# A search for routing thresholds with its operands in another order, and four pieces of work at other places

## The chip, the cores and the metric

The kernel runs on one core of a Trainium2 chip. The metric is the device time of one launch in microseconds; three launches of the kernel before gave 239.91, 240.69 and 241.59.

## The reference

Two layers run over 4 x 512 tokens of width 128. Each has a cross attention to 32 context rows for each batch, and a feed-forward block. Layer 0's block lets each of 8 experts choose its 256 best tokens:

```python
x = x + _L0_xattn_ref(_layernorm(x), ctx_1024, ...)   # 16 heads, rotary
x = x + _L0_ffn_ref(_layernorm(x), Wr, br, W_up, ...)
x = x + _L1_xattn_ref(_layernorm(x), ctx_1024, ...)   # 8 heads, rotary
x = x + _L1_ffn_ref(_layernorm(x), W1, b1, W2, b2)    # 8 linear pairs
# inside _L0_ffn_ref
Sm = softmax(xf @ Wr + br)               # (2048, 8)
G_t, idx_t = top_k(Sm.T, 2048 // 8)      # each expert's 256 best tokens
mid = silu(tokens @ Wu + bu)             # tokens = xf[idx]
out = mid @ W_down + b_down
y = zeros.at[idx].add(G * out)
```

## The kernel before

The program is written out by hand, engine by engine, with semaphores; no scheduler moves anything. Each engine runs its own list in order, so the order of the work is the order of the code. Tokens lie as 16 tiles of 128; tile after tile is normalised, transposed and projected.

First attention: batch by batch, with TensorE (`pe_attention`), ScalarE (`act_attention`) and VectorE (`dve_attention`) handing tiles on to each other. At its end TensorE does `pe_values` of the last batch, `pe_project_out` of batch 2 (L575), `pe_spread` (L528), the transposes of batch 1 (L440), a first `combined` product (L1289) and `pe_project_out` of batch 3. VectorE does `invert` (L757), `residual` of batch 2 (L769 and the moments), `scale`, `residual` of batch 3.

The threshold search: `weight` holds the softmax of each token for each expert (128 partitions x 16 tiles x 8 experts). Ten steps find each expert's 256th largest value, three bits of its float32 pattern in each. A step writes 8 trial values for each expert (`cand`: the `base` found so far, OR the step's bits, L1149), compares all tokens with 7 of them on VectorE (`above`, L1155, in two halves of 8 tiles), counts the ones on TensorE with a matrix of ones (16 matmuls of 56 columns, L1342, bank 2), keeps the trials that at least 256 tokens reach (`found`, L1163) and takes their largest as the next base (L1166). The four "upper" steps work on the high 16 bits as bfloat16, the six "wide" steps on float32. `cand` and `hit` are laid out expert by expert, `p e k`, for the wide steps; in the comparison the expert runs innermost, so that the trial operand steps by 8 words. The upper steps' tiles are stored trial by trial, but L1149 and L1163 walk through them expert by expert.

Between the counts TensorE has other work: `bias_rows` (L1325) after steps 0 and 1, `combined` (L1289) after 2 to 4, `bias_everywhere` (L1334) after 5 and 6, `keep_clock` (L582: six matmuls whose results are not used) after 7 and 8. VectorE does `dve_rotate_keys` for the second attention (L412 to L415) inside step 0, `dve_values` (L428) in step 1, `bias_sum` (L1129) in steps 7 and 8. GpSimd meanwhile spreads the rotated keys into block form (`keys`, L433, eight instructions), then builds `c_one`, the diagonal of bias rows, from ScalarE's copy `c_raw` (L1038, then L894). After the search VectorE makes `picks` (L1171), positions and one-hot codes, and `slot_token` (L1212); GpSimd's gathers (L928) wait for that and feed the experts.

Of the kernel before, what the change touches and what calls it, by code (L numbers as in the profile page):

```python
# [8 lines left out]
B, SEQ, D = 4, 512, 128  # L9
KV = 32  # L10
P = 128
N_TOK = B * SEQ
TILES = N_TOK // P
# [13 lines left out]
STEPS = 10  # L27
UPPER_STEPS = 4
CANDS = (1 << BITS) - 1
# [51 lines left out]
def build(nc, ins, out):  # L81
    with ExitStack() as ctx:
# [3 lines left out]
        def sem(name):  # L86
            return ctx.enter_context(nc.semaphore(name))
# [24 lines left out]
        def k32(name):  # L112
            return c32[:, C32[name][0]:C32[name][1]]
# [59 lines left out]
        c_raw = recip[:, 0:2 * D]  # L173
# [23 lines left out]
        hit_hi = [halves(hit[1][:, :, :], BF16)[:, i, :, :] for i in range(2)]  # L197

# [29 lines left out]
        class Attention:  # L228
# [58 lines left out]
        c_psum, c_raw_ready, c_one_ready, cb_psum, c21_ready = (  # L287
            sem("c_psum"), sem("c_raw_ready"), sem("c_one_ready"), sem("cb_psum"), sem("c21_ready"))
# [4 lines left out]
        stored = sem("stored")  # L293

# [289 lines left out]
        def pe_attention(pe, L, n, aside):  # L584
# [63 lines left out]
            pe_values(pe, L, B - 1)  # L648
            pe_project_out(pe, L, B - 2)
# [58 lines left out]
        def dve_attention(dve, chain, L, n, resid, early):  # L708
# [73 lines left out]
            for b in range(B):  # L782
                if b >= 1 and few(L, b - 1):
                    scale(b - 1)
                if b + 1 < B:
                    maximum(b + 1)
                if 1 <= b < B - 1:
                    residual(b - 1)
                if b + 2 < B:
                    query(b + 2)  # L790
                if few(L, b):
                    invert(b)
                else:
                    normalise(b)
            residual(B - 2)
# [75 lines left out]
        def _(pool):  # L871
# [18 lines left out]
            def bias_diagonal():  # L890

                pool.wait_ge(c_raw_ready, 1)
                for half in range(2):
                    P_.tensor_tensor(c_one[:, 4 * half:4 * half + 4, :],  # L894
                                     c_raw[:, half * D:(half + 1) * D][:, None, :].to_broadcast([P, 4, D]),
                                     k32("crow")[:, 4 * half:4 * half + 4][:, :, None].to_broadcast([P, 4, D]),
                                     ALU.mult).then_inc(c_one_ready, 1)

# [92 lines left out]
        def _(act):  # L991
# [46 lines left out]
            nc.scalar.activation(c_raw[:, :], bank[7][:, 0:2 * D], ACT.Copy).then_inc(c_raw_ready, 1)  # L1038
# [36 lines left out]
        def _(dve):  # L1075
# [58 lines left out]
            between = {0: lambda: dve_rotate_keys(dve, chain, att[1]), 1: lambda: dve_values(dve, att[1]),  # L1134
                       7: lambda: bias_sum(0), 8: lambda: bias_sum(1)}
            for s in range(STEPS):
# [3 lines left out]
                                                               (cand, hit, weight, I32, F32))  # L1140
                after = hit_hi if s + 1 < UPPER_STEPS else hit
                base = found[s % 2][:, :, 0:1]
                step_bits = (kbits[:, s * 8:(s + 1) * 8].bitcast(I16)[:, 1:16:2] if upper else
                             kbits[:, s * 8:(s + 1) * 8])[:, None, :].to_broadcast([P, EXPERTS, 8])
                if s == 0:
                    chain.step(V.tensor_copy(tried[:, :, :], step_bits))
# [6 lines left out]
                for h in range(2):  # L1153
                    half = slice(h * TILES // 2, (h + 1) * TILES // 2)
                    V.tensor_tensor(above[:, :, half, :],  # L1155
                                    tokens[:, None, half, :].to_broadcast([P, CANDS, TILES // 2, EXPERTS]),
                                    cf[:, :, None, :].to_broadcast([P, CANDS, TILES // 2, EXPERTS]),
                                    ALU.is_ge).then_inc(above_ready, 1)
# [3 lines left out]
                cnt = bank[2][:, 0:CANDS * EXPERTS].rearrange("p (k e) -> p e k", k=CANDS)  # L1162
                chain.step(V.scalar_tensor_tensor(found[s % 2][:, :, 1:8], cnt, float(CAP), tried[:, :, 1:8].bitcast(value_type),  # L1163
# [6 lines left out]
            limit = hit[STEPS % 2][:, :, 0:1].rearrange("p e o -> p o e").to_broadcast([P, TILES, EXPERTS])  # L1170
# [100 lines left out]
        def _(pe):  # L1271
# [44 lines left out]
            pe_project_keys(pe, att[1])  # L1316
# [13 lines left out]
            def bias_everywhere(half):  # L1330

                pe.wait_ge(w21_ready, GEMMS)
                pe.wait_ge(c_one_ready, half + 1)
# [40 lines left out]
            pe.wait_ge(c_raw_ready, 1)  # L1374
# [194 lines left out]
```

## Time and profile before

| what | us |
|---|---|
| median of three launches | 240.69 |
| profiled launch | 242.09 |
| its span, first to last instruction | 240.3 |
| VectorE busy, of the span | 144.2 (60%) |
| TensorE matmuls busy, of the span | 179.8 (75%) |
| GpSimd busy, of the span | 103.6 (43%) |
| mean granted TensorE clock, of full speed | 0.900 |

The profiled launch took 1.8 us more than its span. Shares of busy time are averages over stages with different limits; a stage is read from the engine that the next stage waits for. In a timeline row, the bracket at the end says how long the engine sat idle and what released it.

### The profile page before, as it was taken

To read this page: it belongs to the slowest core of one execution; us is meant where nothing else is said; L and a number is where in the kernel's file an instruction comes from. 1 tells how busy PE (TensorE), PEld (TensorE's weight loads), DVE (VectorE), ACT (ScalarE), POOL (GpSimd) and SP (SyncE) were. 2 spreads that over 40 slices of the span, in tenths; PEclk is the share of its full clock that TensorE was granted. 3 is DMA by queue.
4 is the path that set the end of the run, shared out by engine and by line. 5 is a ranking of instruction groups with operands and counts; after the bars stand their busy time and mean duration, and the time that the engine had idled before them with its cause. 6 is when DMAs were issued, how large, how long until landed. Compare 5 with 4: busy or idle time off the path is not lost.

```text
span 240.3 us, 3240 instructions
## 1 busy us (share of the span) xinstructions
PE 179.8 (75%) x1172; PEld 115.0 (48%) x1172; DVE 144.2 (60%) x373; ACT 63.6 (26%) x144; POOL 103.6 (43%) x143
## 2 busy tenths in 40 slices
PE   4879899999897576868679099290018798999971
PEld 4754335353784564324338089290016343655661
DVE  0776799996562977888400121124358968666675
ACT  2311523335242012000014044140002233454250
POOL 3191997505140740000277647768304145083372
PEclk9997999999999977699799979857558999999997
DMA  6999999811011100000022111256960000000013
GB/s 170 391 388 429 413 386 309 271 44 46 3 46 44 14 1 0 0 3 0 0 58 61 45 34 45 43 153 146 232 243 4 0 1 3 0 0 3 0 44 131
DMA packets 19694, 25.25 MB, mean 105 GB/s; under 512 B 3936, under 2 KB 15840, under 8 KB 18912
## 3 DMA queue, kind: packets, MB, share of 16 engines
q1 hardware_dynamic: 17184, 22.09, 25.8%
q0 software_dynamic: 1920, 2.16, 5.2%
q10 hardware_dynamic: 576, 0.80, 1.0%
q8 instruction: 9, 0.15, 0.2%
q14 instruction: 5, 0.04, 0.1%
HBM read 17.65 MB, written 7.41 MB: 104 GB/s over the span
## 4 chain that ended last, share of the span: by engine, by line
PE 31%; issue 22%; POOL 20%; DVE 15%; DMA 7%; ACT 4%; ACTq 0%; DVEq 0%; POOLq 0%
POOL y L941 9%; PE bank L505 8%; POOL w L928 6%; PE bank L566 4%; PE bank L468 3%; PE bank L575 3%; DMA ctx_rows<-in_ctx 2%; DMA y<-xn_t,slot_token 2%; DVE stats L802 2%; PE bank L482 2%; PE bank L1289 2%; PE bank L440 2%; DVE m_max L735 2%; PE bank L512 2%; PE bank L528 2%
## 5 line engine op out<-in xcount | busy, mean ns | idle before, releaser
L928 POOL DMA_INDIRECT w<-dispatch_rows,slot_token x16 | 15.5, 968 | 35.9 <-DVE slot_token L1212 31.4
L1218 DVE TENSOR_SCALAR xn_t<-bank,w 128x128 f32<-128x128 f32 x16 | 4.9, 346 | 40.2 <-PE bank L1412 29.2
L941 POOL DMA_INDIRECT y<-xn_t,slot_token x16 | 22.1, 1383 | 10.0 <-DVE xn_t L1218 5.9
L505 PE MATMUL bank<-q_t,k_bd 128*128 128x512 f32 x48 | 26.1, 635 | 0.0
L1275 PE MATMUL bank<-zero 128*128 128x128 f32 x40 | 8.8, 405 | 19.2 <-DMA x_add<-y 16.3
L1402 PE MATMUL bank<-rows_t,w_up 128*128 128x256 f32 x48 | 14.8, 454 | 10.9 <-issue 5.7
L843 POOL TENSOR_SCALAR ln_v<-moments 128x4 f32<-128x4 f32 x10 | 2.0, 195 | 47.3 <-DVE moments L805 47.2
L468 PE MATMUL bank<-xn_t,w_att 128*128 128x512 f32 x32 | 16.3, 623 | 1.7 <-ACT xn_t L658 1.5
L1275 PEld LDWEIGHTS bank<-zero 128*128 128x128 f32 x40 | 8.3, 313 | 19.3 <-issue 16.5
L690 ACT ACTIVATE probs<-bank 128x512 f32<-128x512 f32 x24 | 14.0, 595 | 10.8 <-PE bank L512 10.8
L1046 ACT ACTIVATE rows_t<-bank 128x256 f32<-128x256 f32 x8 | 3.1, 383 | 51.1 <-PE bank L1392 35.6
L735 DVE TENSOR_REDUCE m_max<-bank 128x16 f32<-128x512 f32 x24 | 15.0, 682 | 2.3 <-PE bank L482 2.1
L1402 PEld LDWEIGHTS bank<-rows_t,w_up 128*128 128x128 f32 x48 | 10.1, 225 | 13.1 <-issue 5.9
L1342 PE MATMUL bank<-above,csm 128*128 128x56 bf16 x160 | 8.3, 200 | 10.1 <-DVE above L1155 10.1
L582 PE MATMUL bank<-csm 128*128 128x512 f16 x58 | 14.8, 406 | 0.0
L1342 PEld LDWEIGHTS bank<-above,csm 128*128 128x128 f16 x160 | 6.2, 104 | 16.5 <-DVE above L1155 16.4
L658 ACT ACTIVATE xn_t<-bank 128x512 f32<-128x512 f32 x16 | 9.5, 594 | 15.6 <-PE bank L440 15.4
L815 ACT ACTIVATE ln_s<-moments,eps 128x4 f32<-128x4 f32 x16 | 4.7, 296 | 33.1 <-DVE moments L805 33.0
L1412 PE MATMUL bank<-w_down,hidden 128*128 128x128 f32 x96 | 13.5, 299 | 0.0
L482 PE MATMUL bank<-k_bdr,q_tr 128*128 128x512 f32 (+1 forms) x32 | 11.1, 418 | 3.0 <-ACT q_tr L667 2.3
L1412 PEld LDWEIGHTS bank<-w_down,hidden 128*128 128x128 f32 x96 | 13.2, 217 | 0.2
L440 PE MATMUL bank<-c,xn 128*128 128x128 f32 x64 | 11.0, 290 | 1.5 <-DVE xn L834 0.8
(154 smaller groups left out, 390.8 us busy)
## 6 DMA issues: line engine op xcount, KB each, us to landing
y<-zero SPq DMA_DIRECT2D x4, 1024.0 KB, 17.3
w2t<-in_w2t SPq DMA_DIRECT2D x1, 2048.0 KB, 13.5
w<-in_w SPq DMA_DIRECT2D x1, 2048.0 KB, 17.9
w_down<-in_w_down SPq DMA_DIRECT2D x1, 1536.0 KB, 23.4
x_in<-in_x SPq DMA_DIRECT2D x4, 256.0 KB, 6.9
dispatch_rows<-xn SPq DMA_DIRECT2D x4, 256.0 KB, 2.4
x_in<-y SPq DMA_DIRECT2D x1, 1024.0 KB
xn<-y SPq DMA_DIRECT2D x1, 1024.0 KB, 4.9
```

Source lines behind the costliest of these rows:

```text
L440: last = nc.tensor.transpose(dst[:, j * P:(j + 1) * P], xn[:, TPB * b + j, :], k32("ident"))
L468: return nc.tensor.matmul(dst[:, :], w_att[L.a][:, (W_Q, W_QS)[i], :], rhs, start=True, stop=True)
L482: last = nc.tensor.matmul(dst[:, k * width:(k + 1) * width], q_tr[b % 2][:, j * P:(j + 1) * P], k_bdr[:, b, 0:width], start=True, stop=True)
L505: nc.tensor.matmul(score_bank[v % 2][:, :], k_bd[:, b, g * P:(g + 1) * P], q_t[b % 2][:, :], start=True, stop=False)
L582: nc.tensor.matmul(dst[:, :], ksm("ones"), ksm("neg0"), start=True, stop=True)
L735: nc.vector.tensor_reduce(m_max[:, i * per:(i + 1) * per, 0:L.heads], ring[u % 3][:, :].rearrange("p (j h k) -> p j h k", j=per, h=L.heads ...
L928: P_.indirect_dma_start(rows[:, c, :], None, dispatch, bass.IndirectOffsetOnAxis(ap=slot_token[:, c:c + 1].bitcast(U32), axis=0)).then_inc ...
L941: P_.indirect_dma_start(y[e % Y_BUFFERS], bass.IndirectOffsetOnAxis(ap=slot_token[:, c:c + 1].bitcast(U32), axis=0), expert_out[:, e, h, : ...
L1275: nc.tensor.matmul(TX[:, 0:P], zero[:, :], zero[:, :], start=True, stop=True)
L1342: last = nc.tensor.matmul(bank[2][:, 0:CANDS * EXPERTS], ksm("ones"), above[:, :, t, :], start=(t == 0), stop=(t == TILES - 1))
L1402: last = nc.tensor.matmul(pair[f // 2][:, (f % 2) * CAP:(f % 2 + 1) * CAP], w_up[:, e // 2, f, :], rows_t[e % 2][:, :], start=True, stop=True)
L1412: last = nc.tensor.matmul(bank[6 + e % 2][:, h * D:(h + 1) * D], hidden[e % 2][:, f, h * P:(h + 1) * P], w_down[:, e, f, :], start=(f == 0 ...
```

## The change

Wide steps: `cand` and `hit` are seen trial by trial (`cand_w`, `hit_w`: trial outermost, expert innermost), and every instruction of a step now walks trial by trial, the upper ones too. Only the reduction L1166 still reads expert by expert, which is now a step of 8 elements in the wide steps. The wide comparison is cut into 10 and 6 tiles instead of 8 and 8 (`counted_parts`); the upper one stays at 8 and 8.

Second attention's keys: TensorE's `pe_project_keys(att[1])` and VectorE's `dve_rotate_keys(att[1])` move to the end of the first attention; GpSimd's `keys(att[1])` waits for the first attention's scores and VectorE's last normalised tiles instead of a rotation in step 0.

Bias diagonal: ScalarE writes `c_one` itself, eight copies of 128 x 128 out of PSUM, each with a column of `crow` as its scale; `c_raw` and GpSimd's two products go.

```diff
+FIRST_WIDE = 10
...
+        by_candidate = lambda words: words.rearrange("p e k -> p (e k)").rearrange("p (k e) -> p e k", e=EXPERTS)
+        cand_w = by_candidate(cand[:, :, :])
+        hit_w = [by_candidate(hit[i][:, :, :]) for i in range(2)]
...
+        def counted_parts(s):
+            cut = TILES // 2 if s < UPPER_STEPS else FIRST_WIDE
+            return slice(0, cut), slice(cut, TILES)
...
             pe_values(pe, L, B - 1)
+            if L.a == 0:
+                pe_project_keys(pe, att[1])
             pe_project_out(pe, L, B - 2)
...
+            if L.a == 0:
+                dve.wait_ge(L.k_bd_pool, 2 * B - 1)
+                dve_rotate_keys(dve, chain, att[1])
             residual(B - 2)
...
+            pool.wait_ge(att[0].scores_ready, B * att[0].hg)
+            pool.wait_ge(xn_dve[1], TPB)
             keys(att[1])
-            bias_diagonal()
...
-            nc.scalar.activation(c_raw[:, :], bank[7][:, 0:2 * D], ACT.Copy).then_inc(c_raw_ready, 1)
+            for g in range(GEMMS):
+                half = g // 4
+                nc.scalar.activation(c_one[:, g, :], bank[7][:, half * D:(half + 1) * D], ACT.Copy,
+                                     scale=k32("crow")[:, g:g + 1]).then_inc(c_one_ready, 1)
...
-            between = {0: lambda: dve_rotate_keys(dve, chain, att[1]), 1: lambda: dve_values(dve, att[1]),
+            between = {1: lambda: dve_values(dve, att[1]),
...
-                             kbits[:, s * 8:(s + 1) * 8])[:, None, :].to_broadcast([P, EXPERTS, 8])
+                             kbits[:, s * 8:(s + 1) * 8])[:, :, None].to_broadcast([P, 8, EXPERTS])
+                tried_k = tried.rearrange("p e k -> p k e")
...
-                    chain.step(V.tensor_tensor(tried[:, :, :], base.bitcast(bits_type).to_broadcast([P, EXPERTS, 8]), step_bits,
-                                               ALU.bitwise_or))
+                    chain.step(V.tensor_tensor(tried_k, base.bitcast(bits_type).rearrange("p e o -> p o e")
+                                               .to_broadcast([P, 8, EXPERTS]), step_bits, ALU.bitwise_or))
...
-                cf = tried[:, :, 1:8].bitcast(value_type).rearrange("p e k -> p k e")
+                cf = tried_k[:, 1:8, :].bitcast(value_type)
+                for part in counted_parts(s):
...
-                cnt = bank[2][:, 0:CANDS * EXPERTS].rearrange("p (k e) -> p e k", k=CANDS)
+                cnt = bank[2][:, 0:CANDS * EXPERTS].rearrange("p (k e) -> p k e", k=CANDS)
...
             last.then_inc(logit_psum, 1)
-            pe_project_keys(pe, att[1])
             pe_project_values(pe, att[1])
...
-                    if t % (TILES // 2) == 0:
-                        pe.wait_ge(above_ready, 2 * s + 1 + t // (TILES // 2))
+                    for i, part in enumerate(counted_parts(s)):
+                        if t == part.start:
+                            pe.wait_ge(above_ready, 2 * s + 1 + i)
```

Where instructions move. TensorE at the end of the first attention, before; `probs` are the attention weights, `recip_few` the inverted sums, and `w` with `w2t` are the operands of `combined`:

```order
L566 MATMUL bank<-probs,v_bd 32x512 x4
L557 MATMUL bank<-probs,csum 32x128 x16
L575 MATMUL bank<-w_att,att_t 128x128 x4
L528 MATMUL bank<-recip_few,csum 128x128 x4
L440 MATMUL bank<-c,xn 128x128 x4
L1289 MATMUL bank<-w2t,w 128x128 x4
L575 MATMUL bank<-w_att,att_t 128x128 x4
```

and now:

```order
L573 MATMUL bank<-probs,v_bd 32x512 x4
L564 MATMUL bank<-probs,csum 32x128 x16
L395 MATMUL bank<-ctx_t,w_att 128x128
L396 MATMUL bank<-ctx_t,w_att 128x128
L582 MATMUL bank<-w_att,att_t 128x128 x4
L535 MATMUL bank<-recip_few,csum 128x128 x4
L447 MATMUL bank<-c,xn 128x128 x4
L1297 MATMUL bank<-w2t,w 128x128 x4
L582 MATMUL bank<-w_att,att_t 128x128 x4
```

The two key projections (L395, L396) stand in front of the projection of batch 2, and with it of everything down to the router. VectorE at the same place, before; L757 is the inversion, L769 the residual of batch 2:

```order
L757 RECIPROCAL recip_few<-bank 128x128
L769 TENSOR_TENSOR x_mid<-bank,x_add 128x512
L802 BN_STATS stats<-x_mid 128x6 x4
L805 BN_AGGR moments<-stats 128x2 x4
L761 TENSOR_TENSOR att_t<-bank,recip 128x512
L769 TENSOR_TENSOR x_mid<-bank,x_add 128x512
```

and now:

```order
L766 RECIPROCAL recip_few<-bank 128x128
L419 TENSOR_TENSOR k_a<-bank,rope 128x128
L420 TENSOR_TENSOR k_b<-bank,rope 128x128
L422 TENSOR_TENSOR k_rot<-k_a,k_b 128x128
L778 TENSOR_TENSOR x_mid<-bank,x_add 128x512
L814 BN_STATS stats<-x_mid 128x6 x4
L817 BN_AGGR moments<-stats 128x2 x4
L770 TENSOR_TENSOR att_t<-bank,recip 128x512
L778 TENSOR_TENSOR x_mid<-bank,x_add 128x512
```

The three rotation instructions (L419 to L422) stand between the inversion and the residual of batch 2. VectorE at the search's first step, before:

```order
L1146 COPY cand<-kbits 128x8x8
L1147 MEMSET hit 128x4
L1155 TENSOR_TENSOR above<-pos_h,cand 128x7x64 x2
L412 TENSOR_TENSOR k_a<-bank,rope 128x128
L413 TENSOR_TENSOR k_b<-bank,rope 128x128
L415 TENSOR_TENSOR k_rot<-k_a,k_b 128x128
L1163 SCALAR_TENSOR_TENSOR hit<-bank,cand 128x8x7
L1166 TENSOR_REDUCE hit<-hit 128x8
```

and now:

```order
L1154 COPY cand<-kbits 128x64
L1155 MEMSET hit 128x4
L1163 TENSOR_TENSOR above<-pos_h,cand 128x7x64 x2
L1171 SCALAR_TENSOR_TENSOR hit<-bank,cand 128x56
L1174 TENSOR_REDUCE hit<-hit 128x8
L1157 TENSOR_TENSOR cand<-hit,kbits 128x64
```

The rotation is gone from between the comparison and the reading of the counts, and the small instructions walk 56 or 64 elements in one run.

## Rows read from the trace of the kernel before

**Rows 1.** The page's costliest groups: busy, mean ns, then idle time and its releaser.
```profile
L928 POOL DMA_INDIRECT w<-dispatch_rows,slot_token x16 | 15.5, 968 | 35.9 <-DVE slot_token L1212 31.4
```

**Rows 2.** Timeline of VectorE in the search: start us, us, instruction, idle before it.
```profile
80.43 0.90 DVE L1149 TENSOR_TENSOR cand<-hit,kbits 128x64 int16<-128x64 int16 x1
...
89.50 0.22 DVE L1149 TENSOR_TENSOR cand<-hit,kbits 128x64 int32<-128x64 int32 x1
...
89.75 1.84 DVE L1155 TENSOR_TENSOR above<-weight,cand 128x448 bf16<-128x448 f32 x2
...
92.07 0.21 DVE L1163 SCALAR_TENSOR_TENSOR hit<-bank,cand 128x56 f32<-128x56 f32 x1 [0.48 <-PE bank L1342]
...
92.57 0.23 DVE L1149 TENSOR_TENSOR cand<-hit,kbits 128x64 int32<-128x64 int32 x1
...
108.39 0.39 DVE L1171 TENSOR_TENSOR picks<-weight,hit 128x128 bf16<-128x128 f32 x1
```

**Rows 3.** Groups by shape in the search, 77.9 to 108.7 us.
```profile
L1155 DVE TENSOR_TENSOR above<-weight,cand 128x448 bf16<-128x448 f32 x12 | 11.0, 961 | 0.2
...
L1325 PE MATMUL bank<-w2t,b1c 128*32 128x128 f32 x64 | 2.8, 334 | 0.0
...
L433 POOL TENSOR_TENSOR k_bdr<-k_rot,c 128x256 fp32r<-128x256 f32 x4 | 2.6, 650 | 11.1 <-DVE k_rot L415 11.1
...
L1149 DVE TENSOR_TENSOR cand<-hit,kbits 128x64 int16<-128x64 int16 x3 | 2.3, 778 | 0.1
...
L1163 DVE SCALAR_TENSOR_TENSOR hit<-bank,cand 128x56 bf16<-128x56 f32 x4 | 1.6, 405 | 1.2 <-PE bank L1342 1.2
...
L1129 DVE TENSOR_TENSOR c<-bank,b2b 128x512 f32<-128x512 f32 x2 | 1.4, 682 | 0.0
...
L1166 DVE TENSOR_REDUCE hit<-hit 128x8 f32<-128x64 f32 x6 | 1.3, 222 | 0.2
...
L1163 DVE SCALAR_TENSOR_TENSOR hit<-bank,cand 128x56 f32<-128x56 f32 x6 | 1.3, 211 | 2.3 <-PE bank L1342 2.3
...
L1166 DVE TENSOR_REDUCE hit<-hit 128x8 bf16<-128x64 bf16 x3 | 0.8, 268 | 0.1
```

**Rows 4.** Single lines of code: duration ns min/median/max, first and last start.
```profile
L743 DVE TENSOR_TENSOR m_hl<-m_max,m_hl x8: 192/210/949, 20.5 to 217.2; 128x64 bf16<-128x64 f32 x4, 128x32 bf16<-128x32 f32 x4
...
L1185 DVE TENSOR_TENSOR pos_a<-pos_a,pos_b x1: 291/291/291, 111.1 to 111.1; 128x128 f32<-128x128 f32 x1
...
L1231 DVE TENSOR_TENSOR x_in<-x_in,x_add x2: 683/687/691, 179.0 to 183.3; 128x512 f32<-128x512 f32 x2
...
L1155 DVE TENSOR_TENSOR above<-pos_h,cand x8: 377/392/798, 78.3 to 87.9; 128x448 bf16<-128x448 bf16 x8
...
L1023 ACT ACTIVATE w<-bank x8: 277/277/277, 66.2 to 93.0; 128x128 f32<-128x128 f32 x8
```

**Rows 5.** Timeline of TensorE's matmuls in the search.
```profile
98.36 2.04 PE L1334 MATMUL bank<-q_ab,c 128*128 128x512 f32 x2
...
104.58 1.46 PE L582 MATMUL bank<-csm 128*128 128x512 f16 x6
...
107.47 0.38 PE L1342 MATMUL bank<-above,csm 128*128 128x56 bf16 x8 [0.49 <-DVE above L1155]
```

**Rows 6.** Stretches: length; busy PE, PEld, DVE, ACT, POOL; granted clock; DMA; GB/s.
```profile
95.80:99.10 3.30, 2.97 (x19) 1.26 (x18) 2.52 (x6) 0.00 (x0) 0.00 (x0) 0.50 0.00 0
...
140.00:150.00 10.00, 10.00 (x67) 9.08 (x66) 1.83 (x6) 4.38 (x12) 5.96 (x7) 0.94 0.14 38
```

**Rows 7.** Timeline of all engines at the first attention's end.
```profile
61.50 0.97 PEld L575 LDWEIGHTS bank<-w_att,att_t 128*128 128x128 f32 x8 [0.20 <-issue]
...
65.05 1.13 PE L1289 MATMUL bank<-w2t,w 128*128 128x128 f32 x8 [0.83 <-ACT xn_t L658]
...
67.11 0.69 DVE L769 TENSOR_TENSOR x_mid<-bank,x_add 128x512 f32<-128x512 f32 x1 [1.82 <-PE bank L575]
...
75.92 0.29 DVE L1109 TENSOR_REDUCE l_max<-bank 128x16 f32<-128x128 f32 x1 [4.49 <-PE bank L1314]
```

More of the change, by code:

```diff
@@ L286, in build @@
         x2_ready = sem("x2_ready")
-        c_psum, c_raw_ready, c_one_ready, cb_psum, c21_ready = (
-            sem("c_psum"), sem("c_raw_ready"), sem("c_one_ready"), sem("cb_psum"), sem("c21_ready"))
+        c_psum, c_one_ready, cb_psum, c21_ready = (
+            sem("c_psum"), sem("c_one_ready"), sem("cb_psum"), sem("c21_ready"))
         w21_psum, w21_ready = sem("w21_psum"), sem("w21_ready")
@@ L888, in keys @@
                         spread_keys(P_, L, b, dst).then_inc(L.k_bd_pool, 1)
[L890 to L897, printed above, removed]
             pool.wait_ge(xn_dve[0], TPB)
@@ L1139, in _ @@
                 tried, found, tokens, bits_type, value_type = ((cand_hi, hit_hi, weight_hi, I16, BF16) if upper else
-                                                               (cand, hit, weight, I32, F32))
-                after = hit_hi if s + 1 < UPPER_STEPS else hit
+                                                               (cand_w, hit_w, weight, I32, F32))
+                after = hit_hi if s + 1 < UPPER_STEPS else hit_w
                 base = found[s % 2][:, :, 0:1]
                 step_bits = (kbits[:, s * 8:(s + 1) * 8].bitcast(I16)[:, 1:16:2] if upper else
-                             kbits[:, s * 8:(s + 1) * 8])[:, None, :].to_broadcast([P, EXPERTS, 8])
+                             kbits[:, s * 8:(s + 1) * 8])[:, :, None].to_broadcast([P, 8, EXPERTS])
@@ L1145, in _ @@
+                tried_k = tried.rearrange("p e k -> p k e")
                 if s == 0:
-                    chain.step(V.tensor_copy(tried[:, :, :], step_bits))
+                    chain.step(V.tensor_copy(tried_k, step_bits))
                     chain.step(V.memset(base, 0.0))
                 else:
-                    chain.step(V.tensor_tensor(tried[:, :, :], base.bitcast(bits_type).to_broadcast([P, EXPERTS, 8]), step_bits,
-                                               ALU.bitwise_or))
+                    chain.step(V.tensor_tensor(tried_k, base.bitcast(bits_type).rearrange("p e o -> p o e")
+                                               .to_broadcast([P, 8, EXPERTS]), step_bits, ALU.bitwise_or))
@@ L1151, in _ @@
                 chain.settle()
-                cf = tried[:, :, 1:8].bitcast(value_type).rearrange("p e k -> p k e")
[L1153 to L1157, printed above, removed]
+                cf = tried_k[:, 1:8, :].bitcast(value_type)
@@ L1158, in _ @@
+                for part in counted_parts(s):
+                    n = part.stop - part.start
+                    V.tensor_tensor(above[:, :, part, :],
+                                    tokens[:, None, part, :].to_broadcast([P, CANDS, n, EXPERTS]),
+                                    cf[:, :, None, :].to_broadcast([P, CANDS, n, EXPERTS]),
                                     ALU.is_ge).then_inc(above_ready, 1)
@@ L1161, in _ @@
                 dve.wait_ge(counted, s + 1)
-                cnt = bank[2][:, 0:CANDS * EXPERTS].rearrange("p (k e) -> p e k", k=CANDS)
-                chain.step(V.scalar_tensor_tensor(found[s % 2][:, :, 1:8], cnt, float(CAP), tried[:, :, 1:8].bitcast(value_type),
+                cnt = bank[2][:, 0:CANDS * EXPERTS].rearrange("p (k e) -> p k e", k=CANDS)
+                chain.step(V.scalar_tensor_tensor(found[s % 2].rearrange("p e k -> p k e")[:, 1:8, :], cnt, float(CAP), cf,
                                                   ALU.is_ge, ALU.mult))
@@ L1167, in _ @@
                 chain.settle()
-            limit = hit[STEPS % 2][:, :, 0:1].rearrange("p e o -> p o e").to_broadcast([P, TILES, EXPERTS])
+            limit = hit_w[STEPS % 2][:, :, 0:1].rearrange("p e o -> p o e").to_broadcast([P, TILES, EXPERTS])
             V.tensor_tensor(picks[:, 0, 0:TILES, :], weight[:, :, :], limit, ALU.is_gt).then_inc(picks_ready, 1)
@@ L1332, in bias_everywhere @@
                 pe.wait_ge(w21_ready, GEMMS)
-                pe.wait_ge(c_one_ready, half + 1)
+                pe.wait_ge(c_one_ready, 4 * (half + 1))
                 nc.tensor.matmul(bank[half][:, :], k32("ones"),
```

3 lines of the change are left out of this document (1 added, 2 removed).

## The prediction

> **What bounds the kernel now.** I read the page's costliest groups first. GpSimd's gathers sit idle for 31.4 us until VectorE's slot_token is there [rows 1], so the experts, and everything behind them, start when the threshold search is over. Between the first OR that has a base and picks, nine steps take 108.39 - 80.43 = 28.0 us [rows 2].
>
> Next the timeline of VectorE in the search. A wide step runs in a ring: OR, comparison, wait for the counts, selection of the trials, largest trial, OR. From 89.50 to 92.57 that is 3.07 us: 0.25 to the comparison, 1.84 for its two halves, 0.48 of waiting for TensorE, and 0.50 for selection and reduction [rows 2]. VectorE is the long part, so a shorter comparison shortens the step, as long as TensorE has finished its other work by then.
>
> Last, the groups by shape. One wide comparison of 448 elements takes 961 ns [rows 3]. Contiguous float32 sums take 291 ns for 128 elements and 687 for 512 [rows 4]: 1.03 ns an element and 0.16 us fixed, so 448 should take 0.62. The excess is 0.34 us, 0.76 ns an element. Is it the step of 8 words in the trial operand, or the bfloat16 result of float32 inputs? A contiguous subtraction with the latter form takes 192 to 210 ns for 32 and 64 elements [rows 4], which is on the same line. I put the excess down to the step.
>
> **The change part by part.** *Wide comparisons.* Contiguous, by the line above: 560 elements (10 tiles) 0.74 us, 336 (6 tiles) 0.50; two halves overlap by 2 x 0.96 - 1.84 = 0.08, so the pair takes 1.16 against 1.84. Six steps: **-4.1**.
>
> *The wait for the counts.* Eight matmuls take 0.38 us [rows 5]. The first ten get about 0.48 us of them done while the second part is compared; six are left, some 0.3, and with 0.1 for the hand-overs the wait is 0.41 instead of 0.48. It counts in the four steps without a bias sum (0.68 of VectorE work in the same place, [rows 3]): **-0.3**. Of 10 and 6 itself I expect little: with 8 and 8 the second half would come later and leave about the same sum.
>
> *The upper steps' small instructions.* The 16-bit OR takes 778 ns, the 32-bit one of as many elements, contiguous, 0.23 [rows 2, 3]. The 16-bit one both writes with a step and runs beside GpSimd's key spreads (650 ns each), so both causes go. Three times 0.55: **-1.65**. The 16-bit selection takes 405 ns against 211 for the wide one, with nothing else different but the stepped 16-bit operands [rows 3]; four times: **-0.8** (bounds 0 and -0.8). The slowest upper comparison took 798 ns against a median of 392 [rows 4], in the stretch in which GpSimd spreads: **-0.4**.
>
> *Rotation out of step 0.* Three instructions like the 291 ns ones, some 0.8 us, stand where the wait of 0.48 would be: **-0.2**.
>
> *picks.* Two instructions of 128 elements read the limit with the same step: 2 x 128 x 0.76 ns = **-0.2**.
>
> *What gets dearer in the search.* The wide reduction now reads with a step of 8 words. Contiguous it takes 222 ns, the upper one, which steps already, 268 [rows 3]: 6 x 0.05 = **+0.3**. The Trainium skill speaks against this edit more strongly: Vector Engine (DVE) Microarchitecture Reference, section 5.2, gives 1.73 to 2.5 ns a column for streams that hop at every element, against 1.05. An estimate from its dearest line is 64 x 1.45 ns = 0.09 us a reduction, and the sum would be 0.3 us higher.
>
> *The bias diagonal.* Eight copies like w21's 277 ns ones [rows 4] make 2.2 us of ScalarE, after the bias rows of step 1. Behind them stand the copies of the last three w21 products, and bias_everywhere after step 5 waits for all of these. Four steps lie between: nothing, and 0 to +0.5 if the copies with a scale should cost twice as much. The work that hides it is the search itself.
>
> *The end of the first attention.* The two key projections go in front of the projection of batch 2. TensorE's eight passes there issue in 0.97 us [rows 7], 0.12 each; two float32 products are four passes: 0.5. Behind them are queued that projection, the spread of the inverted sums, the transposes and combined; combined waits for ScalarE's xn_t, which follows the spread [rows 7], so the delay runs through to the router: **+0.5**. VectorE's 0.8 us of rotation stand between the inversion and residual 2, but VectorE later sits idle for 1.82 us ahead of residual 3 until TensorE is ready [rows 7]; that covers it. If the cover were gone, it would cost another 0.3. Bounds 0 and 0.8. Taking the keys out from behind the logits is worth nothing, since TensorE waits for softmax there.
>
> *TensorE's other work in shorter steps.* From the last count to the first part's comparison a wide step now has about 0.25 + 0.31 + 0.25 + 0.74 + 0.05 = 1.6 us, an upper one 1.25. keep_clock takes 1.46 at the full clock [rows 5] and just fits. bias_everywhere took 2.04 in a stretch whose granted clock was 0.50, that is 1.2 GHz [rows 5, 6]; at 2.4 GHz half of it fits, at 1.2 it is late by 0.45, twice. The bias rows take 1.4 each in the mean [rows 3], late by 0.15, twice. keep_clock at 1.2 GHz would be late by 1.3, twice. Bounds 0 and +3.8. I take **+0.4**, near the lower end: the same matmuls now lie in a shorter time, so the clock should fall less often than before.
>
> Sum: -4.1 - 0.3 - 1.65 - 0.8 - 0.4 - 0.2 - 0.2 + 0.3 + 0.5 + 0.4 = -6.45, say -6.5. Against the profiled launch, 242.09 (span 240.3 and 1.8 around it), this gives 235.6. That launch was 1.4 above the median of three, 240.69, so I forecast **234.2**.
>
> **The rivals.**
>
> *The clock.* At 1.2 GHz through the whole search the late work costs 3.8 instead of 0.4, and each step's wait grows from 0.48 by some 0.17 (the six wide waits sum to 2.3 [rows 3], two of them in the half-clock stretch), 1.4 over eight more steps: 234.2 + 3.4 + 1.4 = 239.0. Against it: denser matmuls, and full clock in most of the search now. The Trainium skill, TensorE: Matmul & The Clock Gate, section HAM oscillation, says that the throttle returns when TensorE pauses between bursts. The counts come in bursts, so by that rule the 239.0 would be due.
>
> *The edit does not do what it says.* If the comparison's excess is not the step, the pair stays at 1.84 and picks stay as they are: 234.2 + 4.3 = 238.5. The subtraction in rows 4 speaks against it, though it is short.
>
> *A new collision.* GpSimd's eight spreads (650 ns each, 5.2 us in all) now start with VectorE's last normalised tiles, and softmax starts 4.5 us after those [rows 7], so the last spread may meet one or two softmax instructions: up to 650 ns each, 235.5. The Trainium skill, SBUF — State Buffer, section Who interferes with whom, says that a VectorE instruction with two SBUF inputs and a GpSimd one that reads SBUF block each other for the whole instruction. By that rule the softmax difference, which reads PSUM, would go free, and the gain of the 16-bit OR is the block alone.
>
> *Slower.* The experts come earlier against the clock's changes. From 140 to 150 us TensorE is busy for all of 10.0 us at 0.94 of full clock, GpSimd for 5.96 [rows 6]: there TensorE sets the pace of the scatters. At 1.2 GHz through that stretch its work would take about 9 us longer: 243.2. It decides once some 7 of these us are at the lower clock. Nothing ahead of the stretch changes on TensorE, so I hold it unlikely.
>
> **How the numbers follow.** Forecast 79%, the new collision 7, the clock through the whole search 6, the comparison without gain 5, slower 3. The forecast's own range is the base's spread (239.91 to 241.59, about 0.9 each way) on a gain of 5 to 8: low 231.9, where the late work costs nothing, the moved keys little, and the base falls low; high 237.0, where the clock takes 2 us more, or the 16-bit selection stays as it is and the collision happens. These hold 86% of the cases, less what the ends lose. About 1% (2.4 us) is what a measurement of this kernel can tell from no change. Faster by more: the forecast, the collision and half of the two weak cases, 0.92; within 1%: 0.05; slower: 0.03.
>
> **What would show each step.** In the profile after: wide comparisons of about 0.74 and 0.50 us; wide steps of 2.4 us and 2.6 with a bias sum; 16-bit ORs of 0.23 to 0.3 with GpSimd idle beside them; 16-bit selections near 0.21; a wide reduction of 0.27; residual 3's projection 0.5 us later; and from the OR of step 1 to picks about 21 us instead of 28.0. I would be wrong if the wide pair stayed above 1.5 us, if counts started late after bias_everywhere or keep_clock, or if the first attention's end grew by more than 0.8.

## The result, and the profile after

The changed kernel takes 233.42 us in the median of 10 launches (232.27 to 235.25), the kernel before 240.62 in the median of 10 on the same chip: a ratio of 0.9702, 95% interval 0.9668 to 0.9735, or 7.2 us less. The profiled launch took 233.9 us, its span is 232.1, its mean granted clock 0.919. Medians here and below are over all launches of a kernel; a ratio leaves out a launch that lies more than 1.5% above the fastest of its kernel, of which runs 3, 4, 8 and 10 have one each.

The search lies between two events: l_max, where softmax begins, and slot_token, for which the gathers wait. From the one to the other VectorE took 118.15 - 75.92 = 42.23 us before, and takes 109.98 - 75.11 = 34.87 now, 7.36 less:

```profile
118.15 0.17 DVE L1212 CAST slot_token<-bank 128x16 int32<-128x16 f32 x1 [0.48 <-PE bank L1377]
...
109.98 0.17 DVE L1220 CAST slot_token<-bank 128x16 int32<-128x16 f32 x1 [0.48 <-PE bank L1385]
```

The first row is from before, the second from after. The ten steps themselves, from the first trial values to picks, went from 30.40 (77.99 to 108.39) to 23.25 (77.17 to 100.42). From the inversion of batch 3 to l_max it is 0.22 us longer (14.53 after 14.31), and from slot_token to the end of the span the same within 0.03 (122.15, 122.12). So all of it is in the search, and -7.36 + 0.22 = -7.14 is close to the 7.2 between the medians. The two spans differ by more, 8.2 us, because that inversion itself starts at 61.61 us before and at 60.58 now. In the profiled launches of all runs it starts anywhere from 60.43 to 63.03, so this part is scatter.

The page's costliest groups after, beside [rows 1]:

```profile
L932 POOL DMA_INDIRECT w<-dispatch_rows,slot_token x16 | 15.5, 968 | 39.6 <-DVE slot_token L1220 35.1
```

The gathers' wait grew, from 31.4 to 35.1 us, although slot_token comes 8 us earlier. GpSimd's spreads and products, which stood in front of that wait, are gone from there, so the idle time begins earlier. Idle time of an engine measures how long it had nothing to do, not how late it is.

The timeline of VectorE in the search after, the counterpart of [rows 2] (start us, us, instruction, idle before it):

```profile
79.19 0.23 DVE L1157 TENSOR_TENSOR cand<-hit,kbits 128x64 int16<-128x64 int16 x1
...
81.36 0.22 DVE L1171 SCALAR_TENSOR_TENSOR hit<-bank,cand 128x56 bf16<-128x56 f32 x1 [0.62 <-PE bank L1350]
...
81.91 0.23 DVE L1157 TENSOR_TENSOR cand<-hit,kbits 128x64 int16<-128x64 int16 x1
...
85.88 0.23 DVE L1157 TENSOR_TENSOR cand<-hit,kbits 128x64 int32<-128x64 int32 x1
86.14 1.16 DVE L1163 TENSOR_TENSOR above<-weight,cand 128x560 bf16<-128x560 f32 x2
87.73 0.21 DVE L1171 SCALAR_TENSOR_TENSOR hit<-bank,cand 128x56 f32<-128x56 f32 x1 [0.42 <-PE bank L1350]
...
88.28 0.22 DVE L1157 TENSOR_TENSOR cand<-hit,kbits 128x64 int32<-128x64 int32 x1
...
100.42 0.29 DVE L1179 TENSOR_TENSOR picks<-weight,hit 128x128 bf16<-128x128 f32 x1
```

The ring of a wide step is 88.28 - 85.88 = 2.40 us instead of 3.07: the same instructions, with 1.16 in place of 1.84 for the comparison and 0.42 in place of 0.48 for the wait. The 16-bit OR takes 0.23 instead of 0.90. One thing here is not as forecast: the second row ends a wait of 0.62 us behind v_bd, the instruction of `dve_values` in step 1, and step 1 takes 81.91 - 79.19 = 2.72 us, while steps 2 and 3 take 1.99 and 1.98.

The groups by shape in the search after, beside [rows 3]:

```profile
L1163 DVE TENSOR_TENSOR above<-weight,cand 128x560 bf16<-128x560 f32 x6 | 4.5, 742 | 0.2
L1163 DVE TENSOR_TENSOR above<-weight,cand 128x336 bf16<-128x336 f32 x6 | 3.0, 500 | 0.0
L1163 DVE TENSOR_TENSOR above<-pos_h,cand 128x448 bf16<-128x448 bf16 x8 | 2.8, 388 | 0.2
L1174 DVE TENSOR_REDUCE hit<-hit 128x8 f32<-128x64 f32 x6 | 1.6, 268 | 0.2
...
L1171 DVE SCALAR_TENSOR_TENSOR hit<-bank,cand 128x56 f32<-128x56 f32 x6 | 1.3, 212 | 1.7 <-PE bank L1350 1.7
L1171 DVE SCALAR_TENSOR_TENSOR hit<-bank,cand 128x56 bf16<-128x56 f32 x4 | 0.9, 217 | 2.1 <-PE bank L1350 2.1
...
L1157 DVE TENSOR_TENSOR cand<-hit,kbits 128x64 int16<-128x64 int16 x3 | 0.7, 225 | 0.1
```

Comparison 742 and 500 ns, reduction 268, selection 217, OR 225: each within 10 ns of what the prediction worked out.

TensorE's timeline and stretches of 2 us after (columns as in [rows 5] and [rows 6]):

```profile
78.53 1.94 PE L1332 MATMUL bank<-w2t,b1c 128*32 128x128 f32 x32
...
81.25 1.31 PE L1332 MATMUL bank<-w2t,b1c 128*32 128x128 f32 x32
...
89.92 1.10 PE L1341 MATMUL bank<-q_ab,c 128*128 128x512 f32 x2
...
94.71 1.46 PE L589 MATMUL bank<-csm 128*128 128x512 f16 x6
...
78.00:80.00 2.00, 2.00 (x44) 1.79 (x46) 1.37 (x6) 0.00 (x0) 0.00 (x0) 0.59 0.47 33
80.00:82.00 2.00, 2.00 (x48) 1.51 (x42) 1.31 (x5) 0.00 (x0) 0.00 (x0) 0.56 0.00 0
82.00:84.00 2.00, 1.94 (x47) 1.64 (x36) 1.42 (x6) 1.36 (x6) 0.00 (x0) 1.00 0.05 12
```

From 82 us on the granted clock is 1.00, and bias_everywhere (1.10 a product) and keep_clock (1.46) fit into their steps; before, the stretch of bias_everywhere was at 0.50 [rows 5, 6]. But from 78 to 82 us it is at 0.59 and 0.56, and the bias rows after step 0 take 1.94 us. That is where step 1 loses its time.

The end of the first attention after (all engines, as [rows 7]):

```profile
60.47 0.49 PE L395 MATMUL bank<-ctx_t,w_att 128*128 128x128 f32 x2
60.58 0.96 DVE L766 RECIPROCAL recip_few<-bank 128x128 f32<-128x128 f32 x1 [3.33 <-PE bank L564]
...
61.02 1.06 PE L582 MATMUL bank<-w_att,att_t 128*128 128x128 f32 x8
...
75.11 0.29 DVE L1116 TENSOR_REDUCE l_max<-bank 128x16 f32<-128x128 f32 x1 [4.49 <-PE bank L1322]
```

The key projections delay the projection of batch 2 from 60.47 to 61.02, as forecast; counted from the inversion, l_max is late by only 0.22. That figure is firm: from the inversion to l_max it is 14.30 or 14.31 us in the three profiled launches with the keys at their old place (before, runs 1 and 3) and 14.52 or 14.53 in the ten others.

### The profile page after: what moved, and what is told of

Read it like the earlier page. It is cut to its first block, busy times and chain, and to the rows that moved or that the text cites. A ratio compares the mean times of both kernels' runs of the same rounds, so it can differ in the third digit from the quotient of the medians.

```text
span 232.1 us, 3246 instructions
## 1 busy us (share of the span) xinstructions
PE 175.1 (75%) x1172; PEld 112.7 (49%) x1172; DVE 136.5 (59%) x373; ACT 65.5 (28%) x151; POOL 103.2 (44%) x141
## 4 chain that ended last, share of the span: by engine, by line
PE 30%; issue 22%; POOL 18%; DVE 16%; DMA 8%; ACT 4%; ACTq 0%; DVEq 0%; POOLq 0%
POOL y L945 9%; PE bank L512 7%; POOL w L932 6%; PE bank L573 4%; PE bank L475 3%; PE bank L582 3%; DVE m_max L744 3%; DVE stats L814 3%; DMA ctx_rows<-in_ctx 3%; DMA y<-xn_t,slot_token 3%; PE bank L1297 2%; PE bank L447 2%; PE bank L519 2%; PE bank L489 2%; PE bank L535 2%
## 5 line engine op out<-in xcount | busy, mean ns | idle before, releaser
L932 POOL DMA_INDIRECT w<-dispatch_rows,slot_token x16 | 15.5, 968 | 39.6 <-DVE slot_token L1220 35.1
L945 POOL DMA_INDIRECT y<-xn_t,slot_token x16 | 24.2, 1515 | 9.9 <-issue 5.0
L512 PE MATMUL bank<-q_t,k_bd 128*128 128x512 f32 x48 | 24.8, 605 | 0.0
L1350 PE MATMUL bank<-above,csm 128*128 128x56 bf16 x160 | 7.5, 193 | 5.9 <-DVE above L1163 5.9
L878 POOL TENSOR_TENSOR xn<-xn,rstd 128x512 f32<-128x512 f32 x10 | 11.1, 1106 | 0.8
```

The lines of the kernel that those rows point to most:

```text
L512: nc.tensor.matmul(score_bank[v % 2][:, :], k_bd[:, b, g * P:(g + 1) * P], q_t[b % 2][:, :], start=True, stop=False)
L932: P_.indirect_dma_start(rows[:, c, :], None, dispatch, bass.IndirectOffsetOnAxis(ap=slot_token[:, c:c + 1].bitcast(U32), axis=0)).then_inc ...
L945: P_.indirect_dma_start(y[e % Y_BUFFERS], bass.IndirectOffsetOnAxis(ap=slot_token[:, c:c + 1].bitcast(U32), axis=0), expert_out[:, e, h, : ...
```

## The experiments

Each stands beside the kernel before, run on the same chip. Single launches of one kernel scatter by 1 to 2 us either way, in part in the stretch behind slot_token (118.8 to 122.2 us in the profiled launches of before, after and runs 1 to 4), so the ten steps of each profiled launch are given too: 30.40 before, 23.25 after.

**1. Keys back in the search.** The changed kernel with the key projections behind the logits and the rotation in step 0, so that GpSimd spreads during the upper steps:

```diff
-            if L.a == 0:
-                pe_project_keys(pe, att[1])
...
-                dve_rotate_keys(dve, chain, att[1])
...
-            between = {1: lambda: dve_values(dve, att[1]),
+            between = {0: lambda: dve_rotate_keys(dve, chain, att[1]), 1: lambda: dve_values(dve, att[1]),
```

> The changed kernel with the second attention's key projection, rotation and spreads back in the search's first step; the new order of operands, 10 and 6 tiles and ScalarE's diagonal stay. Theory (GpSimd's key spreads hold up VectorE instructions with two SBUF inputs): the 16-bit ORs that run beside the spreads, 225 ns now, go back to 500 to 900 ns, and one upper comparison to about 800; time 234.5 to 235.0. Rival (the old 778 ns came from the walk expert by expert): the ORs stay at 225 to 300 ns and the time at 233.2 to 233.8, since 0.2 us of rotation in step 0 and 0.2 to 0.5 us less at the first attention's end about cancel.

Measured: 233.91 us (4 launches), ratio 0.9733 (0.966 to 0.9805); ten steps 25.03. VectorE's timeline, then GpSimd's spreads:

```profile
80.30 0.31 DVE L1150 TENSOR_TENSOR cand<-hit,kbits 128x64 int16<-128x64 int16 x1
80.64 1.42 DVE L1156 TENSOR_TENSOR above<-pos_h,cand 128x448 bf16<-128x448 bf16 x2
81.99 0.68 DVE L435 TENSOR_TENSOR v_bd<-bank,c 128x512 f32<-128x512 f32 x1
82.59 0.20 DVE L1164 SCALAR_TENSOR_TENSOR hit<-bank,cand 128x56 bf16<-128x56 f32 x1
...
83.14 0.64 DVE L1150 TENSOR_TENSOR cand<-hit,kbits 128x64 int16<-128x64 int16 x1
83.81 1.43 DVE L1156 TENSOR_TENSOR above<-pos_h,cand 128x448 bf16<-128x448 bf16 x2
...
79.92 0.61 POOL L440 TENSOR_TENSOR k_bdr<-k_rot,c 128x256 fp32r<-128x256 f32 x1 [11.01 <-DVE k_rot L422]
...
84.22 0.76 POOL L440 TENSOR_TENSOR k_bd<-k_rot,c 128x256 f32<-128x256 f32 x1
```

Between 79.92 and 84.98 a pair of upper comparisons takes 1.42 us instead of 0.69 and an OR 0.31 or 0.64 instead of 0.23, while v_bd (0.68) and the selection (0.20), which read the counts or the products in PSUM, take what they take without it. The ten steps grow by 1.78 us. That is not the price of the spreads alone, as the clock fell in both launches, at different places. Against run 7, where it did not fall, steps 1 and 2 take 0.83 and 1.14 us more. The median grew by 0.5 only, inside its interval; the stretch behind slot_token was 1.6 us shorter in this profiled launch.

**2. Old walk beside a quiet GpSimd.** The kernel before, with only the keys moved and the diagonal on ScalarE:

```diff
             pe_values(pe, L, B - 1)
+            if L.a == 0:
+                pe_project_keys(pe, att[1])
...
+                dve_rotate_keys(dve, chain, att[1])
...
-            nc.scalar.activation(c_raw[:, :], bank[7][:, 0:2 * D], ACT.Copy).then_inc(c_raw_ready, 1)
+            for g in range(GEMMS):
...
```

> The kernel before with only the moves: keys at the end of the first attention, diagonal on ScalarE; operands and halves as before. GpSimd is idle in the search. Theory: the 16-bit ORs, 778 ns before, fall to about 300, the upper comparisons to 0.39, the 16-bit selections stay at 405 ns; time about 1.9 us under before, 238.7. Rival (the walk alone): the ORs stay above 600 ns, and the time within 0.6 us of before, 240.0 to 240.6.

Measured: 239.77 us (10 launches), ratio 0.9943 (0.9902 to 0.9984); ten steps 28.31. Groups by shape, and the wait behind the search:

```profile
L1163 DVE SCALAR_TENSOR_TENSOR hit<-bank,cand 128x56 bf16<-128x56 f32 x4 | 1.6, 408 | 1.6 <-PE bank L1341 1.6
...
L1149 DVE TENSOR_TENSOR cand<-hit,kbits 128x64 int16<-128x64 int16 x3 | 1.3, 445 | 0.1
...
107.38 2.02 PE L1359 MATMUL bank<-picks,csm 128*128 128x256 bf16 x16
...
109.50 0.42 DVE L1181 TENSOR_TENSOR pos_k<-bank,picks 128x256 f32<-128x256 f32 x1 [1.80 <-PE bank L1359]
```

The 16-bit OR takes 445 ns, not about 300, and the time is 1.1 us above the 238.7 expected. With this run the four cases stand side by side: old walk beside a busy GpSimd 778, old walk alone 445, new walk beside it 310 to 640, new walk alone 225. So 0.22 of the 0.55 us belongs to the walk and 0.33 to GpSimd. The selection stays at 408 ns without GpSimd: its gain is the walk alone. The median moved by 0.9 us, though the ten steps gave 2.09. In the profiled launch 0.97 of it was given back right behind the search: the clock was at 0.50 there, the prefix products took 2.02 us, and pos_k waited 1.80 instead of 0.83. Whether other launches lost it there too is not seen.

**3. The wide layout alone.** The kernel before, with only the wide steps trial by trial, halves of 8 and 8:

```diff
...
-                                                               (cand, hit, weight, I32, F32))
+                                                               (cand_w, hit_w, weight, I32, F32))
...
```

> The kernel before with the wide steps alone laid out trial by trial, halves of 8 and 8 tiles; upper steps, keys and diagonal as before. Theory: a wide comparison of 448 elements falls from 961 to 620 ns, the six wide steps get about 0.68 us shorter each, the wide reduction rises from 222 to 268 ns; time about 4.2 us under before, 236.4. Rival (the excess came from bfloat16 results of float32 inputs, or the counts would be late): pair of comparisons above 1.5 us, or the wait for the counts above 0.9 us in steps without a half clock; time 238.5 or more.

Measured: 236.63 us (4 launches), ratio 0.9868 (0.9787 to 0.9949); ten steps 26.87.

```profile
L1163 DVE TENSOR_TENSOR above<-weight,cand 128x448 bf16<-128x448 f32 x12 | 7.0, 621 | 0.2
...
L1179 DVE TENSOR_REDUCE hit<-hit 128x8 f32<-128x64 f32 x6 | 1.6, 268 | 0.2
```

621 ns instead of 961 for the same 448 elements, types and tiles: the excess was the step of 8 words, and the bfloat16 result had no part in it. Runs 2 and 3 give -2.09 and -3.53 in the ten steps. The 1.53 that is left to -7.15 is what the trial-by-trial walk saves in the upper steps once GpSimd is quiet: three ORs by 0.22, four selections by 0.19, the first copy by 0.11 make 1.53. That it closes to the digit is luck. The changed kernel also has the cut into 10 and 6 tiles (0.05 in each of four steps, run 4), which neither run has; in run 3 GpSimd's two products met a pair of upper comparisons (1.64 us), where before they met the third OR; and the clock fell at other places in each launch. The four selections and the ORs are shown one by one, the split of the whole is only argued.

**4. Halves of 8 and 8 in the changed kernel.**

```diff
-FIRST_WIDE = 10
+FIRST_WIDE = 8
```

> The changed kernel with the wide comparison in halves of 8 and 8 tiles. Theory (the cut is worth next to nothing): the wait for the counts is 0.48 instead of 0.42 us in the four steps without a bias sum, nothing in the two with one; time +0.25, 233.4 to 233.9, not to be told from the changed kernel. Rival (the cut is what lets TensorE keep up): waits of 0.6 us and more, time +1.2, 234.6.

Measured: 233.58 us (4 launches), ratio 0.9666 (0.9566 to 0.9767); ten steps 23.38, wide steps without a bias sum 2.44 to 2.45, wait 0.47. The cut is worth 0.05 us a step, as the theory has it.

**5. Parts of 12 and 4** (one launch), the same line with 12:

> The changed kernel with the wide comparison cut into 12 and 4 tiles. Theory (pair of comparisons 1.16 us whatever the cut; 12 tiles are ready 0.12 us later than 10, and TensorE then needs 16 matmuls in a row): wait for the counts 0.45 us, wide steps without a bias sum 2.42 instead of 2.39; ten steps 23.3 at the same clock. Rival (a smaller last part is simply better): wait under 0.36, steps of 2.33 us.

Measured: 233.05 us in one launch; comparisons of 858 and 384 ns, wait 0.38, wide steps of 2.35, ten steps 23.10. The rival's 2.33 is nearer: the last count still shrinks with the second part. It is worth another 0.05 a step (2.40 to 2.35), no more.

**6. The diagonal back on GpSimd** (one launch), the rest as changed:

```diff
-            for g in range(GEMMS):
-                half = g // 4
-                nc.scalar.activation(c_one[:, g, :], bank[7][:, half * D:(half + 1) * D], ACT.Copy,
-                                     scale=k32("crow")[:, g:g + 1]).then_inc(c_one_ready, 1)
+            nc.scalar.activation(c_raw[:, :], bank[7][:, 0:2 * D], ACT.Copy).then_inc(c_raw_ready, 1)
...
             keys(att[1])
+            bias_diagonal()
```

> The changed kernel with the bias diagonal back on GpSimd (ScalarE's copy of 128 x 256, then two GpSimd products of 1.04 us each). Theory (GpSimd instructions hold up VectorE instructions with two SBUF inputs, whatever they compute): the upper comparisons of step 2 or 3 that meet the products take 0.5 to 1 us longer; ten steps longer by 0.5 to 1.5 us, time 234 to 235. Rival (the diagonal's place is worth nothing): every upper comparison 0.39, ten steps 23.25.

Measured: 235.93 us; ten steps 24.13, 0.88 more. VectorE, then GpSimd:

```profile
85.35 0.22 DVE L1179 SCALAR_TENSOR_TENSOR hit<-bank,cand 128x56 bf16<-128x56 f32 x1 [1.02 <-PE bank L1358]
...
85.90 0.40 DVE L1165 TENSOR_TENSOR cand<-hit,kbits 128x64 int16<-128x64 int16 x1
86.34 1.43 DVE L1171 TENSOR_TENSOR above<-pos_h,cand 128x448 bf16<-128x448 bf16 x2
...
85.19 2.04 POOL L907 TENSOR_TENSOR q_ab<-recip,c 128x512 f32<-128x512 f32 x2 [7.78 <-ACT recip L1053]
```

The two products block the third OR (0.40) and the comparisons of step 3 (1.43): 0.92 us in that step. So moving the diagonal to ScalarE has a gain of its own. The wait of 1.02 in the first row is not GpSimd's doing: the clock was at 0.50 in 82 to 84 us, and the second bias rows were late, as the first were in the changed kernel.

**7. Seven unused matmuls ahead of the search** (KEEP_SEARCH = 7). In run 5 too, and in all profiled launches so far with the keys moved, the clock fell between 78 and 84 us. TensorE then fills its pause between the logits and the first counts:

```diff
             pe_project_values(pe, att[1])
+            keep_clock(KEEP_SEARCH, bank[6])
```

> The changed kernel with seven more matmuls of 512 columns (results not used) on TensorE behind the value projections, where it sat idle for 1.91 us ahead of the first count. Theory (the only cost of the lower clock left in the search is the late bias rows: 1.94 us after step 0 and 1.31 after step 1, granted clock 0.59 and 0.56): the clock stays at full speed, the bias rows take 1.1 each, step 1 falls from 2.72 to about 2.1 us, the ten steps from 23.25 to about 22.6; time 232.8. Rival (the clock falls later in the search instead, or the extra matmuls hold up the first count): the ten steps stay at 23 us or more, time 233.2 to 234.

Measured: 232.37 us (6 launches), ratio 0.9635 (0.9585 to 0.9686); ten steps 22.47. TensorE's timeline and two stretches:

```profile
76.92 1.67 PE L590 MATMUL bank<-csm 128*128 128x512 f16 x7
78.99 0.68 PE L1352 MATMUL bank<-above,csm 128*128 128x56 bf16 x16 [0.39 <-DVE above L1164]
79.60 1.08 PE L1334 MATMUL bank<-w2t,b1c 128*32 128x128 f32 x32
...
78.00:80.00 2.00, 1.61 (x35) 1.03 (x37) 1.41 (x8) 0.00 (x0) 0.00 (x0) 1.00 0.25 18
80.00:82.00 2.00, 1.72 (x60) 1.38 (x52) 1.90 (x7) 0.00 (x0) 0.00 (x0) 1.00 0.21 15
```

The clock is 1.00 throughout the search, the bias rows take 1.08 twice, and step 1 takes 2.01 instead of 2.72.

**8. The same with parts of 12 and 4.**

> Both small gains together: seven unused matmuls ahead of the search keep TensorE's clock up, and the wide comparison is cut into 12 and 4 tiles. Theory, that the two are independent: the clock stays at full through the search, step 1 stays near 2.0 us, the wide steps without bias sum go from 2.40 to 2.35, ten steps from 22.47 to about 22.2, and a time of about 232.2, not separable from the seven matmuls alone (232.4). Rival, that the longer first part pauses TensorE for longer and the clock falls in some wide step: ten steps of 23 or more, bias_everywhere at 2 us, and about 233.

Measured: 233.31 us (6 launches), ratio 0.9649 (0.9613 to 0.9685); clock 1.00, wide steps of 2.35, ten steps 22.32. Both gains are in the trace. In the median they are not: it lies 0.9 above that of run 7, on another chip, and the intervals of the two ratios overlap.

**9. Two unused matmuls instead of seven** (KEEP_SEARCH = 2), about as much TensorE work as the key projections that the change took from this place:

> Only two unused matmuls ahead of the search: 0.5 us of TensorE's work, as long as the key projections that the change took away from there, so that TensorE's pause before the first counts goes from 1.91 to about 1.45 us. Theory, that this pause decides where the clock falls (launches with a pause of 1.46 to 1.57 us kept it through the bias rows of step 0, those with 1.90 to 2.02 lost it there or in step 1): the clock stays at 1.00 until after step 1, the bias rows take 1.1 us twice, step 1 is about 2.0 us, ten steps 22.5 to 22.9, time 232.8. Rival, that the pauses within the search count as much and only a filled gap helps: the clock falls to 0.50 in 78 to 84 us, a set of bias rows takes 1.9 us, ten steps 23.1 to 23.4, time as of the changed kernel.

Measured: 233.62 us (4 launches), ratio 0.9685 (0.9642 to 0.9728); ten steps 22.50.

```profile
76.88 0.59 PE L590 MATMUL bank<-csm 128*128 128x512 f16 x2
78.95 0.68 PE L1352 MATMUL bank<-above,csm 128*128 128x56 bf16 x16 [1.48 <-DVE above L1164]
79.57 1.08 PE L1334 MATMUL bank<-w2t,b1c 128*32 128x128 f32 x32
```

With a pause of 1.48 us in place of 1.91 the clock stayed at 1.00 from 74 to 108 us. So it need not be the whole pause that is filled, as far as one profiled launch shows.

**10 and 11. Seven matmuls and the changed kernel on one chip.**

> The seven unused matmuls ahead of the search once more, now on the same chip as the changed kernel. Theory, that the half-clock stretch costs 0.8 us: 0.8 us less than the changed kernel in the median, ten steps of 22.5 against 23.2. Rival, that the clock lost there is lost elsewhere in the launch when it is not lost there: the same median within 0.3, with ten steps of 22.5 all the same.

> The changed kernel itself, on the same chip as the one with seven unused matmuls: 0.8 us more than that by the one theory, the same within 0.3 by the other; the clock at about 0.5 in some 4 us between 78 and 84.

Measured: 232.16 us (6 launches; 0.9611, 0.9569 to 0.9652) with the seven, 233.26 (6 launches; 0.9653, 0.961 to 0.9697) without. In the profiled launches the ten steps were 22.50 with the seven, at a clock of 1.00 throughout, and 23.09 without, with 0.50 and 0.66 from 80 to 84 us. The mean granted clock of all launches agrees: 0.917 in run 11, 0.925 in run 9 and 0.932 in run 10, on one chip. The 1.1 us speak for the theory, but the intervals overlap, and run 9 on the same chip is above both in spite of its shorter search. The 0.6 to 0.8 us are shown in the search, not in the launch's time.

## Why the prediction was right, and where its steps were not

**The place and the size.** The forecast was 234.2, 6.5 under the base; the kernel came to 233.4, 7.2 under. From the OR of step 1 to picks it takes 21.2 us where about 21 were said, and the wide steps 2.40, or 2.48 with a bias sum, where 2.4 and 2.6 were.

**Wide comparisons (-4.1), picks (-0.2), reduction (+0.3), 16-bit selection (-0.8).** All as worked out: 6 x 0.68 = 4.1; 291 and 282 ns instead of 385 and 381; 46 ns more each for the reduction; 405 to 217 ns. Run 3 shows the cause of the first alone, run 2 that of the last. The rival without a gain in the comparison is out. The Trainium skill, Vector Engine (DVE) Microarchitecture Reference, section 5.2, has 1.73 ns a column where one source hops at every element, and 2.5 where both sources or the output do so in steps of 24 words. The reduction, whose one source now hops, took 46 ns more for 64 elements, 0.72 ns each, which agrees with the row for one source (0.68 over contiguous) and not with the dearest one, from which I made the estimate.

**Rotation out of step 0 (-0.2).** Step 0 takes 2.13 us with it in run 1 and 1.96 without it in run 7, both at full clock: 0.17.

**The wait for the counts (-0.3).** 0.06 in each of four steps is 0.24. Beyond that, the two waits of 0.65 that stood beside bias_everywhere at half clock in the kernel before are gone, 0.17 each over the usual 0.48, which I had not counted: the idle time ahead of the wide selection fell from 2.3 to 1.7 us.

**The 16-bit OR (-1.65) and the upper comparisons (-0.4).** Sizes 1.66 and, from 3.4 to 2.8 us of busy time, 0.6. The sum was right but its causes were put down wrongly in one place: in the kernel before, the spreads end at 84.8, and the third OR (0.76 us at 86.78) stands beside GpSimd's two diagonal products (85.21 to 87.25):

```profile
86.78 0.76 DVE L1149 TENSOR_TENSOR cand<-hit,kbits 128x64 int16<-128x64 int16 x1
...
85.21 2.04 POOL L894 TENSOR_TENSOR q_ab<-recip,c 128x512 f32<-128x512 f32 x2 [0.45 <-ACT recip L1038]
```

Run 6 shows that these block it as the spreads do the others. Part of this gain, 0.3 by the 445 ns that the old walk takes alone in run 2, therefore belongs to the **bias diagonal**, which I had at 0; ScalarE's eight copies cost nothing, as said: they took 2.17 us from 82.64, and bias_everywhere began at 89.92. The Trainium skill, SBUF — State Buffer, section Who interferes with whom, has the two-input SBUF instructions blocked and those that read PSUM free; run 1 agrees (1.42 beside 0.68 and 0.20). But that the OR's gain would be the block alone, as I had it by that rule, is wrong: run 2 leaves 0.22 of it to the walk.

**The new collision.** It did not happen: the spreads ended at 75.38, and of softmax only l_max, which reads PSUM, lies beside them. The next, softmax's difference, began at 75.43, so no run shows whether it would have gone free.

**The end of the first attention (+0.5).** Over-sized: +0.22. The projections did hold up the queue by 0.55 us. But before, the spread of the inverted sums started only 0.06 us after the inversion's end (62.63 after 62.57), so it had been waiting for VectorE:

```profile
62.62 0.97 PEld L528 LDWEIGHTS bank<-recip_few,csum 128*128 128x128 f32 x8 [0.15 <-DVE recip_few L757]
```

Now it stands behind the projection without a wait. From the projection's start to the spread's it is 0.89 us (61.02 to 61.91) where it was 1.12, and the spread itself takes 0.1 less, which makes up the rest.

**TensorE's other work (+0.4), and the keys' old place (nothing).** Here a step failed, though its size was small. I wrote that taking the keys out from behind the logits "is worth nothing, since TensorE waits for softmax there". The pause ahead of the first counts grew by it, from 1.57 to 1.91 us (before, then after):

```profile
78.79 0.68 PE L1342 MATMUL bank<-above,csm 128*128 128x56 bf16 x16 [1.57 <-DVE above L1155]
...
77.87 0.73 PE L1350 MATMUL bank<-above,csm 128*128 128x56 bf16 x16 [1.91 <-DVE above L1163]
```

In the four launches with a pause of 1.46 to 1.57 us (before, runs 1, 3 and 9) the clock held at least through the bias rows of step 0 (in three of them it fell later in the search), in the six with 1.90 to 2.02 (after, runs 2, 4, 5, 6 and 11) it fell in 78 to 84 us, and in those with 0.39 and 0.40 (runs 7, 8 and 10) it did not fall in the search. Run 9 puts back 0.59 us of work, about what the keys were, and with it the shorter pause, and the clock held. Whether the work or the pause counts is not separated. So not the shorter steps made TensorE late, as I had it, but the emptier pause ahead of them, at the bias rows, where I had put 0.15 a time, and not at bias_everywhere or keep_clock. What it costs in the ten steps is 23.25 - 22.47 = 0.78 us. What I had right is that the clock falls less than before: if a stretch of 2 us is at 1.00 and 0.50 in turn, a mean of c means 4 x (1 - c) us at half clock, which makes 4 x (0.41 + 0.44), 3.4 us, in the search now and some 10 before (0.79, 0.50 and 0.85 from 82 to 88 us; 0.85, three times 0.50 and 0.94 from 92 to 102). The Trainium skill, TensorE: Matmul & The Clock Gate, section HAM oscillation, has the throttle return when TensorE pauses between bursts; its example is of long waits for transfers. The wide steps pause by 0.4 to 0.7 us in every step and stay at 1.00 here, so I had stretched it to pauses for which it was not meant; the long pause ahead of the search agrees with it.

**Slower.** The experts' stretch took as long as before, 122.12 us behind slot_token.

**Added up.** In the ten steps the wide comparisons gave 4.08, the ORs 1.66, the selections 0.75, the upper comparisons 0.61, the half-clock waits beside bias_everywhere 0.34, a third such wait in step 2 (0.73 instead of 0.48) 0.25, the shorter wait for the counts 0.24, the rotation 0.17 and the first copy 0.11. The reduction took 0.28 and the clock's fall 0.78. That makes 7.15, as measured. So the forecast's size is in part luck: the old kernel's half-clock waits (0.59) were not in my sum, the 0.78 stands where I had 0.4 for another reason, and the two nearly cancel.

## What to carry to other kernels

Lay out a small operand so that the innermost loop walks it in one run, and move the step to the one small reduction that must have it: 340 ns a comparison against 46 a reduction. Work that leaves a place takes its cover along: ask what the engine's pause becomes there, not only whether somebody waited. When the gain of an edit is put down to a neighbour's silence, list every instruction that the neighbour runs there, with its times.

## What the runs showed that I had not expected

A 16-bit OR of 64 elements that walks expert by expert, and so writes with a step, takes 445 ns, a contiguous one 225; in 32 bits, contiguous, it is 225 as well. Two matmuls without use (0.6 us) ahead of the search were enough, in the launch that was profiled, to keep TensorE at full clock for the whole of it.
